# Squares of the relu outputs moved from VectorE to ScalarE, and the second tile's gate moved ahead of the next batch's high halves

**Profile.** One profiled execution on the slowest core, in us unless ns is written; L12 is line 12 of the kernel. 1 busy time (PEld: TensorE's weight loads), 2 busy tenths in 40 slices (PEclk: granted clock), 3 DMA queues, 4 the chain that ended last, 5 costly groups with the idle time before them and its releaser, 6 DMA issues.

```text
span 547.0 us, 6842 instructions
## 1 busy us (share of the span) xinstructions
PE 439.3 (80%) x2427; PEld 326.9 (60%) x2435; DVE 432.0 (79%) x849; ACT 229.9 (42%) x333; POOL 257.2 (47%) x258
## 2 busy tenths in 40 slices
PE   5899997577777777787748965989989989998943
PEld 5654445455555556666634834858677867676822
DVE  5777947989989989987648656879998989898753
ACT  0256653433333333322043234455645464645623
POOL 2232513855666665562402253446564656565141
PEclk9999998788788888878878977999998999999966
DMA  8600000000000000000030000000000000000000
GB/s 333 175 0 1 1 2 1 0 0 2 0 0 1 1 0 0 0 1 0 0 153 0 2 0 2 29 8 2 29 2 30 1 30 2 30 0 30 1 30 29
DMA packets 10609, 12.66 MB, mean 23 GB/s; under 512 B 720, under 2 KB 9296, under 8 KB 10576
## 3 DMA queue, kind: packets, MB, share of 16 engines
q1 hardware_dynamic: 9712, 9.77, 5.3%
q10 hardware_dynamic: 864, 2.47, 1.1%
HBM read 8.99 MB, written 3.24 MB: 22 GB/s over the span
## 4 chain that ended last, share of the span: by engine, by line
PE 52%; DVE 26%; issue 9%; ACT 5%; POOL 5%; DMA 1%; ACTq 0%; POOLq 0%; DVEq 0%
PE psum L1127 13%; PE psum L1191 11%; PE psum L1265 7%; PE psum L1182 6%; DVE arena L768 5%; PE psum L1183 5%; DVE arena L794 3%; DVE arena L849 2%; DVE z L590 2%; PE psum L1121 2%; DVE psum L703 2%; DVE k_all L706 1%; ACT z L1012 1%; ACT z L1010 1%; DVE z L704 1%
## 5 line engine op out<-in xcount | busy, mean ns | idle before, releaser
L1265 PE MATMUL psum<-vf_w,arena 128*128 128x192 f32 x396 | 72.8, 335 | 12.3 <-DVE arena L773 9.8
L1265 PEld LDWEIGHTS psum<-vf_w,arena 128*128 128x128 f32 x396 | 65.8, 194 | 15.7 <-DVE arena L773 11.1
L1182 PE MATMUL psum<-k_all,id 128*128 128x272 f32 (+1 forms) x96 | 42.9, 540 | 40.0 <-DVE k_all L706 36.1
L1191 PE MATMUL psum<-arena,id 128*128 128x272 f32 (+1 forms) x240 | 61.9, 408 | 9.0 <-POOL arena L431 5.6
L1191 PEld LDWEIGHTS psum<-arena,id 128*128 128x128 f32 x240 | 48.3, 202 | 18.9 <-DVE arena L698 9.7
L419 POOL TENSOR_TENSOR arena<-arena 128x1056 f32<-128x1056 f32 x12 | 23.4, 1946 | 67.6 <-DVE psum L663 67.6
L1182 PEld LDWEIGHTS psum<-k_all,id 128*128 128x128 f32 x96 | 24.9, 272 | 49.3 <-issue 44.0
L1049 ACT ACTIVATE arena<-psum,col,scale 128x512 f32<-128x512 f32 (+1 forms) x54 | 36.2, 745 | 37.8 <-PE psum L1294 37.2
L1038 ACT ACTIVATE arena<-psum,bias 128x512 f32<-128x512 f32 (+1 forms) x54 | 34.9, 651 | 32.8 <-PE psum L1127 32.8
L768 DVE TENSOR_TENSOR arena<-arena 128x512 f32<-128x512 f32 (+1 forms) x36 | 39.2, 1126 | 2.5 <-ACT arena L1038 2.5
L1003 ACT ACTIVATE psum<-psum 128x1056 f32<-128x1056 f32 x12 | 12.4, 1035 | 66.1 <-PE psum L1183 66.1
(11 more groups left out here) (176 smaller groups left out, 1081.3 us busy)
## 6 DMA issues: line engine op xcount, KB each, us to landing
hid<-txt SPq DMA_DIRECT2D x8, 384.0 KB, 3.7
out<-hid SPq DMA_DIRECT2D x8, 384.0 KB, 2.6
arena<-kf_src ACTq DMA_DIRECT2D x1, 768.0 KB, 7.1
arena<-w SPq DMA_DIRECT2D x1, 768.0 KB, 6.0
arena<-rows SPq DMA_DIRECT2D x1, 672.0 KB, 4.5
arena<-attn_w ACTq DMA_DIRECT2D x1, 576.0 KB, 4.7
vf_w<-vf_src ACTq DMA_DIRECT2D x1, 576.0 KB, 9.5
arena<-tok_w SPq DMA_DIRECT2D x1, 576.0 KB, 11.3
```

The source lines that it names most:

```text
L1182: pe.matmul(gain[par][:, cols], id32[:], slot(k_all, j)[:, at:at + n], start=True, stop=False)
L1191: mm = pe.matmul(gain[par][:, cols], id32[:], part, start=i == 0, stop=i == 2)
L1265: pe.matmul(ps[:, 0:C], kf[:, g, cols], vf_w[:, g], start=g == 0, stop=g == G - 1)
```

**Starting point.**

| what | value |
|---|---|
| median of 3 runs | 547.63 us (546.3 to 548.46) |
| the profiled execution's own time | 548.77 us |
| its span | 547.0 us |
| busy: PE, DVE, ACT, POOL | 439.3, 432.0, 229.9, 257.2 us (80, 79, 42, 47%) |
| squares on DVE (L768) | 36 of them, 39.2 us |
| squares on POOL (L478) | 18 of them, 21.0 us |
| relus on ACT (L1038) | 54 of them, 34.9 us |
| chain of waits, by engine | PE 52%, DVE 26%, issue 9%, ACT 5%, POOL 5% |

**Task.**

```python
# _L0_attn_ref, second half
h = _ln(x, ln2_w, ln2_b)
kf = jnp.square(jax.nn.relu(h @ Wk_f.T))                      # 192 -> 768
x = x + jax.nn.sigmoid(h @ Wr_f.T) * (kf @ Wv_f.T)            # 768 -> 192
...
# _L0_ffn_ref
xq = _quant_act(x0, alpha_a1)
x1 = jnp.einsum('bsd,hd->bsh', xq, wq1)
x1 = jax.nn.gelu(x1 * alpha_w1 * alpha_a1.mean() + b1, approximate=False)
hq = _quant_act(jnp.clip(x1, -10.0, 10.0), alpha_a2)
x2 = jnp.einsum('bsh,dh->bsd', hq, wq2) * alpha_w2 * alpha_a2.mean() + b2
```

**Change tried.** The four squares of each round that VectorE made become `Square` activations on ScalarE, in place, behind the six relus; GpSimd keeps its two. On ScalarE both first `hidden` conversions now come behind the tanh of tile 0, then the tanh of tile 1, and only then the next batch's high halves; the third `hidden` comes behind the tanh of tile 2. On VectorE `round_hidden(1)` comes ahead of the gate of tile 0, and `low_half` ahead of the statistics and the residual of tile 1. The one-time `prepare_scales` follows `prepare_ffn_2` directly.

```diff
@@ -44,6 +44,7 @@
 MAGIC = 1.5 * 2.0 ** 23
 QN, QP = -8.0, 7.0
 POOL_SQUARES = (2, 5)
+ACT_SQUARES = (0, 1, 3, 4)
 UP_BANK = (2, 3, 4, 5, 0, 1)
 CLIP = 10.0
 NEG = -1e38
@@ -762,11 +763,6 @@
                 dve.wait_ge(powers2_ready, s.n + 1)
                 write_z(x1, s, 0, 0).then_inc(z2_ready, 1)
 
-            def squares(s, groups):
-                for g in groups:
-                    dve.wait_ge(kf_relu, s.n * G + g + 1)
-                    V.tensor_tensor(kf[:, g, 0:s.nw], kf[:, g, 0:s.nw], kf[:, g, 0:s.nw], ALU.mult).then_inc(kf_ready, 1)
-
             def gate(s, q):
 
                 dve.wait_ge(gate_tanh, s.before + q + 1)
@@ -861,7 +857,6 @@
                     V.tensor_tensor(y2[:, q:q + n], tile_pair(q // 2)[:, 0:n], twice(scale2[:])[:, 0:n], ALU.mult).then_inc(y2_ready, n)
 
             def round_of(now, last, then, before):
-                mine = [g for g in range(G) if g not in POOL_SQUARES]
                 first = not (now or last)
                 short = now and now.image
                 if then and not first:
@@ -870,17 +865,12 @@
                     prepare_ffn_1()
                 if last:
                     quantize_x(last)
-                if now:
-                    squares(now, mine[:2])
                 if then and short:
                     residual2(then)
                 if last:
                     turned(last)
                 if now and not last:
                     prepare_ffn_2()
-                if now:
-                    squares(now, mine[2:])
-                if now and not last:
                     prepare_scales()
                 if then and not (first or short):
                     residual2(then)
@@ -888,23 +878,23 @@
                     scale_hidden(last, 0)
                     scale_hidden(last, 1)
                     round_hidden(last, 0)
+                    round_hidden(last, 1)
 
                 for q in range(QT):
                     if now and q < now.nt:
                         gate(now, q)
                     if last and q == 0:
-                        round_hidden(last, 1)
                         scale_hidden(last, 2)
                     if last and q == 1:
                         round_hidden(last, 2)
+                    if then and q == 1:
+                        low_half(then, halves2, hi2_ready, lo2_ready)
                     if now and 0 < q <= now.nt:
                         statistics3(now, q - 1)
                     if now and q < now.nt:
                         residual3(now, q)
                     if then and q == 0:
                         normalize2(then)
-                    if then and q == 1:
-                        low_half(then, halves2, hi2_ready, lo2_ready)
                 if now and now.nt == QT:
                     statistics3(now, QT - 1)
                 if last:
@@ -1037,6 +1027,11 @@
                     act.wait_ge(kf_done, s.n * G + g + 1)
                     A.activation(kf[:, g, 0:s.nw], bank[4 + g % 2][:, 0:s.nw], ACT.Relu, bias=bias[:, 6 + g:7 + g], scale=1 / WSCALE).then_inc(kf_relu, 1)
 
+            def squares(s):
+                for g in ACT_SQUARES:
+                    act.wait_ge(kf_relu, s.n * G + g + 1)
+                    A.activation(kf[:, g, 0:s.nw], kf[:, g, 0:s.nw], ACT.Square).then_inc(kf_ready, 1)
+
             def gate(s, q):
                 act.wait_ge(gate_done, s.before + q + 1)
                 at_least(act, gated, s.before + max(q - 1, 0))
@@ -1058,15 +1053,19 @@
             def round_of(now, last, then, before):
                 if now:
                     relus(now)
+                    squares(now)
                 if last:
                     gelus(last)
                 for q in range(QT):
                     if now and q < now.nt:
                         gate(now, q)
-                    if last and q < G // 2:
-                        hidden(last, q)
-                    if then and q == 0:
+                    if last and q == 0:
+                        hidden(last, 0)
+                        hidden(last, 1)
+                    if then and q == 1:
                         high_half(then, halves2, z2_ready, z2_turned, hi2_ready)
+                    if last and q == 2:
+                        hidden(last, 2)
                 if then:
                     take_turned(then, mlp_z16[then.par], z2_turned, z16b_ready)
 
```

**After the run.** The kernel now needs 2.8% less time.

| what | before | after |
|---|---|---|
| median | 548.05 us (4 runs, 546.3 to 549.39) | 532.55 us (4 runs, 532.21 to 532.79) |
| ratio, 95% interval | | 0.9718 (0.9692 to 0.9744) |
| span of the profiled execution | 547.0 us | 531.0 us |
| busy: PE, DVE, ACT, POOL | 439.3, 432.0, 229.9, 257.2 us | 435.9, 393.2, 247.4, 246.4 us |

The account below looks back on a forecast made before the run. TensorE, the engine with most work, was taken to be held once a round by VectorE's queue. Gate waits 11 us, slow matmuls 2 and first rounds 2 made 15 us off 548.05: 533 us, 525 to 542 in 8 of 10 cases.

Parts of the forecast that it names:

- The fourth tile's wait goes, 11 us: TensorE's fourth tile, each round: its wait of about 2.2 us for VectorE's gate goes; 11 of 20.9 us taken off.
- Tile 1's tanh no longer waits for the norm, and its gate follows 2.2 us earlier (408.2 instead of 410.37 us): ScalarE's tanh, at 410.03 us before, freed of the norm; VectorE's gate near 408.2 us, about when tile 2's matmuls end.
- Slower matmuls behind the wait, 2 us: Fourth tile's twelve matmuls, 3.82 us against the first tile's 2.11 us: 1.7 us goes in slowed rounds, 2 us in all.
- A saving of 2 us in the first rounds, where VectorE also prepares weights: First rounds of the stage, with VectorE's weight preparation: 2 us taken off.
- ScalarE has the room: After ScalarE's last relu (396.2 us), four squares of about 0.7 us end near 399.0 us, before fourth-stage matmuls at 400.99 us.
- VectorE's later work comes 1.6 us earlier: VectorE loses some 4.9 us a round; attention output until about 398.5 us limits the residual, later work gains some 1.6 us.
- The rival, that ScalarE's squares push its later work back and with it the transposes and the down projection: ScalarE's 2.8 us of squares delay gelus, hidden conversions, high halves; waits replace the gate's: about 549 us; within 0.5% 0.05.
- The weighing of the halves: Experiments' theory 1: VectorE's squares the larger cause, tanh order the smaller; kernel with squares alone moved 536 to 539 us.

**Why the prediction was right.**

It said 533 us (525 to 542); measured were 532.55 us, 15.5 us less than before.

**The main cause.** Before, TensorE's matmuls for the fourth token tile waited each round for VectorE's gate of tile 1. Two things made that gate late. ScalarE's tanh for it was queued behind the next batch's high halves, and these behind VectorE's layer norm, so that the gate began 1.1 us behind the norm's end although tile 1's sums had been ready 4.0 us before the tanh began. And the norm itself stood in VectorE's queue behind 4.9 us of squares. After the change the gate follows the norm at once, 1.2 us sooner, and the norm ends 17.3 us behind the round's first relu instead of 19.1 us, 1.8 us sooner. The gate comes 3.0 us earlier in the round, and no wait is left. The six waits of the text rounds, read at the weight loads, were 11.1 us, and one group of matmuls behind such a wait ran 1.6 us slower: 12.7 of the 12.8 us that the six text rounds gave up. After the change a round is 24.69 us of TensorE work with no wait, and taking 0.66 us of matmuls off TensorE shortened it by 0.66 us, while the same cut on the kernel before made no difference clear of noise (ratio 0.9991, 0.9975 to 1.0007).

**The two halves.** With the squares on ScalarE and the old order the kernel took 542.2 us, with the new order and the squares on VectorE 538.1 us, against 547.65 us before on the same chip: 5.4 and 9.5 us. Moving only ScalarE's high halves behind the tanh of tile 1 gave 540.2 us, so 7.5 us for one statement. Moving it back in the changed kernel gave 536.5 us, so 4.0 us of the gain hang on it even with the squares gone. The half that moves no work to another engine is worth more. A ready tanh behind a waiting ScalarE instruction waits with it: before, TensorE was done with tile 1 at 406.07 us and the tanh of tile 1 began at 410.03 us, 4.0 us later; in the changed kernel it was done at 400.44 us and the tanh began at 400.48 us. The Trainium skill, "PSUM — Partial Sum Buffer", section "Engine vs sequencer instructions", calls the ScalarE, VectorE and GpSimd queues strict FIFO. The trace agrees, with these 4.0 us.

**Step by step.**

- *The fourth tile's wait goes, 11 us.* Right, 11.1 us, but the size came by luck. The prediction read a row of TensorE's idle time that gave 20.9 us in 12 cases and took about half of them off, with no reason for the half. That row adds two listings of the same six waits, 9.8 us at the matmuls and 11.1 us at their weight loads. Nothing of a second half stayed behind; all six waits went.
- *Tile 1's tanh no longer waits for the norm, and its gate follows 2.2 us earlier (408.2 instead of 410.37 us).* Right for the tanh, not for the gate: VectorE takes the gate behind its own norm, and it began as the norm ended. It came 3.0 us earlier in the round all the same, because the norm came earlier too. Had the norm stayed late the wait would not have gone: with the new order and the squares on VectorE the norm ended 0.3 us earlier than before, and TensorE still waited up to 0.67 us.
- *Slower matmuls behind the wait, 2 us.* One case in this trace, 1.6 us. Right in kind and size.
- *A saving of 2 us in the first rounds, where VectorE also prepares weights.* Measured 3.2 us from the stage's first relu to the first text round with all three batches in flight (50.8 us before, 47.6 after). Neither half does it alone: that part was 0.8 us shorter with the squares alone moved and 0.9 us with the new order alone. What makes up the rest is open, and so is the part of the weight preparation in it. In sum 15 us were forecast, and the spans differ by 16.0.
- *ScalarE has the room.* Right, with more of it: four squares took 2.17 us where 2.8 were forecast from the relu's 0.69 us. The relus read PSUM and have a column as bias; the squares read SBUF and have none. The Trainium skill, "ScalarE: Activation LUTs", section "What ACT_TABLE_LOAD costs", gives 186 ns + 0.833 ns a column for constants as scale and bias, and 93 ns of overlap from one to the next. By that, an estimate for four of 512 columns is 4 x 612 - 3 x 93 = 2,170 ns, and the trace agrees.
- *VectorE's later work comes 1.6 us earlier.* About right for the whole change, where the norm ended 1.8 us earlier in the round; too much for the squares alone, which gave 1.1 us. There the rest of 4.9 us went into VectorE's own waits for the transposed input (1.17 us), the attention output (1.97 us) and the first tanh (0.58 us).
- *The rival, that ScalarE's squares push its later work back and with it the transposes and the down projection.* It didn't come true: in the changed kernel the high halves ran at 401.87 to 402.71 us of a round in which TensorE came to the transposes at 405.23 us and to the down projection at 405.89 us, both without a wait.

The weighing of the halves, first written down for the experiments, was wrong: the squares were taken for the larger cause, at 9 to 12 us, and gave 5.4.

**What to carry to other kernels.**

Look at what stands in front of the late instruction in its own queue before moving work to another engine: here a ready 0.3 us tanh sat behind an instruction that waited for a third engine, and swapping the two gave 7.5 us of 547.7. Work taken from an engine that waits on others is worth only what its own new waits leave, here 5.4 us in the kernel for 4.9 us a round. When a round is its bound engine's work plus one wait, check it so: subtract the bracket from the round, and see whether the same number is left in every variant (24.69 us in the changed kernel and, less the waits, in the one before and in three of the four partial ones; in the one with the new order and VectorE's squares, within 0.1 us).

**What the runs showed of the hardware.**

- The wait in front of a group of matmuls was 2.24 us, in front of their weight loads 2.47 us, and the round grew by the second number. With f32 matmuls, each with its own weight load, the weight-load row is the one to count.
- Twice in the kernel before TensorE waited 2.24 us at this place, and only once the matmuls behind it ran slow. The granted clock of that kernel in 408 to 411, 411 to 414 and 414 to 417 us:

```profile
408.00:411.00 3.00, 0.76 (x8) 0.53 (x6) 1.87 (x6) 1.72 (x3) 0.55 (x1) 0.94 0.00 0
411.00:414.00 3.00, 3.00 (x10) 3.00 (x11) 2.65 (x8) 1.48 (x3) 0.00 (x0) 0.50 0.00 0
414.00:417.00 3.00, 3.00 (x39) 2.94 (x38) 1.43 (x7) 1.52 (x3) 0.00 (x0) 0.99 0.00 0
```

  Behind the length of each stretch stand the busy times of TensorE, its weight loads, VectorE, ScalarE and GpSimd, and then the clock: 0.50 of full speed, 1.2 of 2.4 GHz, behind the wait. With the gate products cut from the kernel before, the wait was 2.73 us in two rounds, and both times the clock was down behind it (0.58 and 0.50). Gate waits of up to 2.21 us were followed by matmuls at full speed in every trace here. The Trainium skill, "TensorE: Matmul & The Clock Gate", section "What's actually happening", has the slow level as the default that activity lifts. The trace agrees: with TensorE busy throughout, the clock went from 0.50 behind the wait to 0.99 in the next 3 us. The times of the kernel before spread over 3.1 us and those of the changed one, with no such wait, over 0.6 us; that the clock makes this spread wasn't tested, and the clock averaged over a run does not order them: of thirteen runs of the kernel before, the longest (549.16 us) had 0.904 and the shortest (546.56 us) 0.900. Part of the differences lies ahead of the changed stage: its first relu came at 287.37 us in the profile with the squares alone moved and at 289.41 us in the kernel before, with nothing changed ahead of it.
- GpSimd became faster when VectorE's squares left: its additions of the output bias in the text rounds went from a median of 967 to 659 ns, and the group of its 18 squares from 1,180 ns (21.0 us in all) to 968 ns each. The Trainium skill, "GPSIMD Engine Reference", section "Specifications", has GpSimd's SBUF interfaces shared with VectorE, with contention from VectorE instructions that read two SBUF inputs, as a square by `tensor_tensor` does. The runs agree: with the squares alone moved the two figures were 663 and 968 ns, with the new order alone 962 and 1,197 ns. The kernel was not bound there.
